# A memory-attention kernel whose hidden product is formed from the evicted keys instead of a precomputed product of weights

## The chip, the cores and the metric

The kernel runs on the 8 cores of one Trainium2 chip as one program; the cores don't exchange data. The metric is device time in microseconds of the slowest core, so each number below is of one execution, and the profile is of the core that ended last in it (core 0).

## What is computed

Four sequences of 1024 tokens with 256 features go through a memory attention and then a feed-forward layer. In the attention every token, normalised, gives keys and values for 8 heads of 128. A memory of two layers (w0, w1) per head is corrected by the gradients of every chunk of 64 tokens, and read by the queries of tokens 63 places on.

```python
kv = ss @ w_kv                       # ss: normalised tokens
...
def chunk_loss(ws, k, lrc, v):       # _mem_mlp: silu(k @ w0) @ w1
    pred = _mem_mlp(ws, k)
    return jnp.sum(jnp.mean((pred - v) ** 2, axis=-1) * lrc)
...
momentum = _assoc_scan(gm, surprise)     # surprise: minus the gradients of w0, w1 by chunk
updates = _assoc_scan(gd, momentum)
...
x = jnp.einsum('bhncd,bhnde->bhnce', q, mem_w0 + updates[0])
vals = jnp.einsum('bhncd,bhnde->bhnce', jax.nn.silu(x), mem_w1 + updates[1])
```

The values read are normalised by head, gated, multiplied with w_combine and added to the tokens. A layer norm follows, then a gated feed-forward (256 to 704 and back) whose weights and inputs are rounded to fp4 in blocks of 16, and another layer norm.

## The kernel before

**Tiling.** Each sequence is shared by two cores; a core writes 512 tokens (4 tiles of 128), but its gradients go over 8 tiles, since the memory's state at its first own token needs what came before. The 8 heads are two groups of 4, so a tile of one group is a step: 16 steps n, each of 128 tokens x 512 columns. Steps 0 to 7 are early ones (4 tiles that lie before the own tokens, first group 0, then group 1); only the weighted sum of their gradients is wanted, and it stays in PSUM. Steps 8 to 15 are the own tokens, tile by tile with both groups, r = n - 8; there each chunk's gradients run through the two scans on VectorE, GpSimd adds the start weights (W = U + w, L444), and the queries of the step before are read.

**One step.** With a1 = silu(h1), h1 = keys times w0, TensorE transposes a1 (L1272), multiplies it with w1 on top of the values, which lie negated in the same PSUM bank (prediction, L1278). VectorE makes of it the output gradient dp (L886). TensorE transposes dp (L1272), ScalarE evicts that (`turned`, L679 or L704), TensorE multiplies it with w1 transposed (L1284), and VectorE makes the hidden gradient dh1 (L1051). In early steps dp and dh1 are multiplied with the weighted a1 and keys into the gradient sums (L1308): layer 0 uses keys and dh1, layer 1 uses a1 and dp, each a step late. The next step's keys, h1 and values are projected from the tokens in the same step (L1245): six matmuls each, since tokens and weights are split in a high and a low half. ScalarE forms a1 of the next step (L605, L608: th and a), VectorE the first part of its slope (L831), GpSimd the rest (L408).

**h1 before.** It is not made from keys: the product wkm = w_k w0 is formed once, per group, from the transposed key weights (`turned_keys`, `hidden_weights`; L1207 on TensorE, L558 and L563 on ScalarE) with low halves on VectorE (L808). Group 0 of it is made before the first tokens' projection, group 1 in step 0. Then h1 is a projection by wkm like that by the key weights. Keys lie in the bank b_mix and are evicted to kk (L613) in the first two steps and in the own-token steps. In the early steps 2 to 7 ScalarE writes them straight from the bank as weighted keys, eight small instructions (L619). GpSimd weights kk of the first two steps.

**What sets the order.** Nothing is scheduled: every engine has a block of code with its instructions in program order, and semaphores between engines (`wait_ge` before, `then_inc` after). The order in `pe`, `act`, `dve` and `pool` is the one that runs. Banks are shared by hand: b_T takes the transposes of a1 and dp, b_mix the keys, the product through w1, the queries and the combined output. The combined output of step r - 1 (`combine`, L1363) is read by VectorE's residual addition (L923, semaphore dve_res), and what writes b_mix next has to wait for it. In the early steps VectorE has, besides, the fp4 rounding of the feed-forward's weights, six operations between dp and dh1 and more behind dh1 (`go(weights, 6)`); in the own-token steps it has the scans (L1018 momentum, L1031 update), the tokens' layer norm and rounding. In the own-token steps TensorE also transposes rounded weights or tokens (`turn`, L1321), which ScalarE evicts (L634).

**The start.** Tokens come in three groups of tiles (first one, then three, then five). ScalarE squares them (L541), GpSimd forms the scale, VectorE applies it (L783), TensorE transposes, ScalarE evicts (L549). The values' weights get their low halves on VectorE (L802). ScalarE's block stands, from there on, as: silu(0), keys(0), columns of the second group, squares of the third group, learning rates, then the steps.

## Time and profile before

| what | value |
|---|---|
| median of the runs shown | 322.1 us (2 runs, 321.63 to 322.56) |
| the profiled execution's own time | 321.9 us |
| its span, first to last instruction on core 0 | 320.1 us |
| spans of the eight cores | 314.5 to 320.1 us |
| mean granted TensorE clock of the cores | 0.959 to 0.977 |

The span is that of the slowest core; the execution's own time is 1.8 us longer. A clock of 1.00 is TensorE's full speed, 0.50 its lower level. PE stands for TensorE's matmuls, PEld for its weight loads (which run beside them), DVE for VectorE, ACT for ScalarE, POOL for GpSimd. In a timeline the last bracket gives how long the engine had been idle, and who ended that; instructions of one kind that follow one another are one row with a count, and a duration reaches to the end of the last, so that the next row can start before it. A product in f32 appears as two records, a transpose as one. Steps can be told by VectorE's dh1 (L1051).

### The profile page before, as it was taken

To read this page: it belongs to the slowest core of one execution; us is meant where nothing else is said; L and a number is where in the kernel's file an instruction comes from. 1 tells how busy PE (TensorE), PEld (TensorE's weight loads), DVE (VectorE), ACT (ScalarE), POOL (GpSimd) and SP (SyncE) were. 2 spreads that over 40 slices of the span, in tenths; PEclk is the share of its full clock that TensorE was granted. 3 is DMA by queue.
4 is the path that set the end of the run, shared out by engine and by line. 5 is a ranking of instruction groups with operands and counts; after the bars stand their busy time and mean duration, and the time that the engine had idled before them with its cause. 6 is when DMAs were issued, how large, how long until landed. Compare 5 with 4: busy or idle time off the path is not lost.

```text
span 320.1 us, 5399 instructions; the slowest of 8 cores (314.5 to 320.1 us)
## 1 busy us (share of the span) xinstructions
PE 287.6 (90%) x2009; PEld 243.5 (76%) x2009; DVE 244.0 (76%) x533; ACT 110.9 (35%) x282; POOL 159.6 (50%) x191
## 2 busy tenths in 40 slices
PE   6889986979999799979999998999999898995993
PEld 5778885969888799868788787878788886663562
DVE  2459759687999692696786988697855879989893
ACT  3466335252363130424242322324343323430220
POOL 3390647335247054184747626564544535594812
PEclk9999999889999799997999999999999999996698
DMA  5998200000000000000000000000000000000001
GB/s 150 235 281 278 80 2 0 3 0 0 2 0 0 3 0 2 0 3 0 2 0 3 0 2 0 2 0 2 1 0 2 2 0 2 1 1 2 0 0 67
DMA packets 8250, 9.04 MB, mean 28 GB/s; under 512 B 1888, under 2 KB 6688, under 8 KB 8224
## 3 DMA queue, kind: packets, MB, share of 16 engines
q1 hardware_dynamic: 8224, 8.69, 9.4%
q8 instruction: 16, 0.26, 0.4%
q14 instruction: 10, 0.08, 0.1%
HBM read 8.17 MB, written 0.52 MB: 27 GB/s over the span
## 4 chain that ended last, share of the span: by engine, by line
PE 53%; DVE 30%; POOL 6%; issue 5%; ACT 2%; DMA 2%; SPq 1%; POOLq 0%; DVEq 0%; ACTq 0%
PE bank L1245 10%; PE bank L1308 8%; PE bank L1272 5%; PE bank L1284 4%; PE bank L1565 4%; PE bank L1278 3%; PE bank L1341 3%; PE bank L1363 2%; PE bank L1392 2%; POOL vrs L424 2%; DVE qm L959 2%; PE bank L1349 2%; PE bank L1375 2%; PE bank L1321 2%; PE bank L1207 2%
## 5 line engine op out<-in xcount | busy, mean ns | idle before, releaser
L408 POOL TENSOR_TENSOR dsl<-th,dsl 128x512 f32<-128x512 f32 x16 | 21.5, 1346 | 77.1 <-DVE dsl L831 77.1
L444 POOL TENSOR_TENSOR W<-U,w 128x512 f32<-128x512 f32 x32 | 41.2, 1288 | 21.2 <-DVE U L1031 21.2
L1031 DVE SCALAR_TENSOR_TENSOR U<-U,gates,mom 128x256 f32<-128x256 f32 x64 | 32.8, 552 | 0.0
L1245 PE MATMUL bank<-wkv_high,cur_high 128*128 128x512 f32 x64 | 28.1, 438 | 1.9 <-DVE cur_low L813 1.0
L1018 DVE SCALAR_TENSOR_TENSOR mom<-mom,gates,bank 128x256 f32<-128x256 f32 x64 | 27.6, 471 | 0.8 <-PE bank L1375 0.8
L1245 PE MATMUL bank<-wkv_high,cur_low 128*128 128x512 f32 x64 | 25.3, 395 | 0.0
L1245 PE MATMUL bank<-wkv_low,cur_high 128*128 128x512 f32 x64 | 25.2, 395 | 0.0
L1392 PE MATMUL bank<-wgu,raw_gate 128*128 128x320 f32 (+1 forms) x64 | 23.2, 511 | 0.0
L1051 DVE SCALAR_TENSOR_TENSOR dh<-dsl,bank 128x512 f32<-128x512 f32 x12 | 8.2, 686 | 15.3 <-PE bank L1284 14.2
L1392 PEld LDWEIGHTS bank<-wgu,raw_gate 128*128 128x128 f32 x64 | 12.9, 212 | 7.5 <-issue 3.1
L1272 PE MATMUL bank<-ident,dp 128*128 128x128 f32 x64 | 10.4, 287 | 8.7 <-DVE dp L886 8.7
L1278 PE MATMUL bank<-w,turned 128*128 128x128 f32 x128 | 18.0, 286 | 0.0
L1278 PEld LDWEIGHTS bank<-w,turned 128*128 128x128 f32 x128 | 16.9, 200 | 1.1 <-ACT turned L667 0.3
L1284 PE MATMUL bank<-w1T,turned 128*128 128x128 f32 x128 | 17.5, 280 | 0.0
L1272 PEld LDWEIGHTS bank<-ident,dp 128*128 128x128 f32 x64 | 7.7, 145 | 12.1 <-DVE dp L886 11.0
L1329 PE MATMUL bank<-yT,wq 128*128 128x128 f32 x128 | 16.3, 280 | 0.0
L667 ACT ACTIVATE turned<-bank 128x512 f32<-128x512 f32 x8 | 4.8, 600 | 33.2 <-PE bank L1272 33.2
L1284 PEld LDWEIGHTS bank<-w1T,turned 128*128 128x128 f32 x128 | 16.0, 196 | 0.1
L1341 PE MATMUL bank<-qT,W 128*128 128x64 f32 x128 | 15.4, 272 | 0.7 <-POOL W L444 0.7
L1341 PEld LDWEIGHTS bank<-qT,W 128*128 128x128 f32 x128 | 15.1, 192 | 1.0 <-POOL W L444 0.9
L1245 PE MATMUL bank<-wkm_high,cur_high 128*128 128x512 f32 x32 | 13.9, 435 | 2.0 <-issue 2.0
L1329 PEld LDWEIGHTS bank<-yT,wq 128*128 128x128 f32 x128 | 14.9, 192 | 0.8
(210 smaller groups left out, 755.6 us busy)
## 6 DMA issues: line engine op xcount, KB each, us to landing
W<-L_attn_w_kv SPq DMA_DIRECT2D x2, 512.0 KB, 7.7
mom<-L_attn_w_combine SPq DMA_DIRECT2D x1, 1024.0 KB, 14.7
wq<-L_attn_w_q SPq DMA_DIRECT2D x1, 1024.0 KB, 15.7
raw_down<-L_ffn_w_down SPq DMA_DIRECT2D x1, 704.0 KB, 11.6
raw_gate<-L_ffn_w_gate SPq DMA_DIRECT2D x1, 640.0 KB, 9.6
raw_up<-L_ffn_w_up SPq DMA_DIRECT2D x1, 640.0 KB, 9.8
W<-L_attn_w_kv SPq DMA_DIRECT2D x2, 256.0 KB, 3.5
wgu<-window SPq DMA_DIRECT2D x1, 512.0 KB, 6.5
```

The lines of the kernel that those rows point to most:

```text
L408: nc.gpsimd.tensor_tensor(dsl[:, :], th[:, :], dsl[:, :], ALU.subtract).then_inc(pool_ds, 1)
L444: nc.gpsimd.tensor_tensor(W_v[:, h:h + 2, c, :], u, w01[:, None, :].broadcast_to([P, 2, 2 * DH]), ALU.add).then_inc(pool_W, 1)
L1018: nc.vector.scalar_tensor_tensor(out=mom_v[:, h, :], in0=mom_v[:, h, :], scalar=gates_v[:, h, chunk:chunk + 1], in1=dW_bank[pair][c][:, e ...
L1031: nc.vector.scalar_tensor_tensor(out=u_new, in0=u_old, scalar=gates_v[:, H + h, chunk:chunk + 1], in1=mom_v[:, h, :], op0=ALU.mult, op1=AL ...
L1245: ins = mm(dst[:, :], cur_v[load % 2][x][:, k, :], w[y][:, k, c0:c0 + GW], start=(k == 0 and j == 0), stop=(stop and k == KD - 1 and j == ...
L1272: ins = tr(b_T[:, h * DH:(h + 1) * DH], src[:, h * DH:(h + 1) * DH], ident[:, :])
L1278: ins = mm(b_pred[:, hs], turned[:, hs], w01[:, DH:2 * DH], start=False, stop=(h == HPG - 1))
L1284: ins = mm(b_mix[:, hs], turned[:, hs], w1T[:, :], start=True, stop=True)
L1308: ins = mm(sum_bank[s][pair][:, (2 * e + layer) * DH:(2 * e + layer + 1) * DH], left[:, s, hs], right[:, hs], start=(i == 0 and layer == 0 ...
L1329: ins = mm(b_mix[:, h * DH:(h + 1) * DH], wq_v[:, k, c0:c0 + DH], yT_v[:, k, col:col + P], start=(k == 0), stop=(k == KD - 1))
L1341: ins = mm(b_x[:, q], W_v[:, hg * HPG + h, c, 0:DH], qT[hg][:, q], start=True, stop=True)
L1392: ins = mm(dst[:, 0:c1 - c0], xT[j][:, k, :], wgu[:, k, part * I_FF + c0:part * I_FF + c1], start=(k == 0), stop=(k == KD - 1))
```

## The change

wkm, its preparation on three engines and its low halves go. Keys are now evicted to kk in every step (half scale, as before); TensorE transposes kk into b_T (`keys_columns`), ScalarE evicts that with scale 2.0 to `turned_k`, and h1 is four f32 matmuls of `turned_k` with w0. The weighted keys of the early steps are formed from kk in SBUF, in two halves of four instructions that ScalarE issues in different steps. kk of steps 2 and 3 may be written only when GpSimd has read that of steps 0 and 1 (pool_kw). The instructions of a step stand in a new order on TensorE and ScalarE; VectorE loses two instructions of low halves per group and one of half weights, SP a wait ahead of its load of the own tokens (the keys' low halves, for which it also waits, remain). The diff, cut to the core:

```diff
-            sp.wait_ge(prep_pe, HG * KD)
...
-                act.wait_ge(wkm_pe, hg * KD + k + 1)
-                nc.scalar.activation(wkm_v[0][:, k, hg * GW:(hg + 1) * GW], prep_bank[hg][k][:, :], ACT.Copy,
-                                     scale=sg[:, k:k + 1]).then_inc(wkm_high, 1)
...
-            turned_keys(0, 0)
-            turned_keys(0, 1)
             token_squares(0)
-            act.wait_ge(sg_in, 16)
-            hidden_weights(0, 0)
             first_columns()
-            hidden_weights(0, 1)
             token_squares(1)
...
             def keys(n):
                 act.wait_ge(pe_k, n + 1)
-                if n < EARLY or n >= N0:
-                    nc.scalar.activation(kk[n % 2][:, :], b_mix[:, :], ACT.Copy, scale=0.5).then_inc(act_k, 1)
-                    return
+                if 2 <= n < 2 + EARLY:
+                    act.wait_ge(pool_kw, 2 * (n - 1))
+                nc.scalar.activation(kk[n % 2][:, :], b_mix[:, :], ACT.Copy, scale=0.5).then_inc(act_k, 1)
+
+            def keys_columns(n):
+                act.wait_ge(pe_kT, n + 1)
+                nc.scalar.activation(turned_k[:, :], b_T[:, :], ACT.Copy, scale=2.0).then_inc(act_kT, 1)
+
+            def weighted_keys(n, s):
+                act.wait_ge(act_k, n + 1)
                 i, hg = tile_of(n), group_of(n)
-                for s in range(2):
-                    for h in range(HPG):
-                        hs = slice(h * DH, (h + 1) * DH)
-                        ins = nc.scalar.activation(kk_w[n % 3][:, s, hs], b_mix[:, hs], ACT.Copy,
-                                                   scale=hw_v[:, i, s, hg * HPG + h:hg * HPG + h + 1])
-                ins.then_inc(act_k, 1)
+                for h in range(HPG):
+                    hs = slice(h * DH, (h + 1) * DH)
+                    ins = nc.scalar.activation(kk_w[n % 3][:, s, hs], kk[n % 2][:, hs], ACT.Copy,
+                                               scale=tw_v[:, i, s, hg * HPG + h:hg * HPG + h + 1])
+                ins.then_inc(act_kw, 1)
...
-            silu(0)
             keys(0)
             columns(*XGROUPS[1])
+            keys_columns(0)
+            silu(0)
             token_squares(2)
             rates_before()
             turned_w1()
                 if n == 0:
                     gates_before()
                     columns(*XGROUPS[2])
-                if n + 1 == EARLY:
-                    act.wait_ge(weights_set, 6)
                 keys(n + 1)
-                silu(n + 1)
-                if n == 0:
-                    for k in range(KD):
-                        turned_keys(1, k)
+                if n >= EARLY:
+                    weighted_keys(n, 1)
+                keys_columns(n + 1)
                 act.wait_ge(pe_dpT, n + 1)
                 nc.scalar.activation(turned[:, :], b_T[:, :], ACT.Copy).then_inc(act_dpT, 1)
-                if n == 0:
-                    for k in range(KD):
-                        hidden_weights(1, k)
+                silu(n + 1)
+                if n + 1 == EARLY:
+                    act.wait_ge(weights_set, 4)
+                if EARLY <= n + 1 < N0:
+                    weighted_keys(n + 1, 0)
...
                 if n < LAST:
-                    silu(n + 1)
+                    keys(n + 1)
+                else:
+                    queries(r)
                 if (n, 0) in TURNS:
                     turn((n, 0))
                 if n < LAST:
-                    keys(n + 1)
-                else:
-                    queries(r)
+                    keys_columns(n + 1)
                 act.wait_ge(pe_dpT, n + 1)
                 nc.scalar.activation(turned[:, :], b_T[:, :], ACT.Copy).then_inc(act_dpT, 1)
                 if r >= 1:
                     retrieve_x(r - 1)
+                if n < LAST:
+                    silu(n + 1)
...
-            def hidden_weights_low(hg, k):
-                dve.wait_ge(wkm_high, hg * KD + k + 1)
-                c = slice(hg * GW, (hg + 1) * GW)
-                nc.vector.scalar_tensor_tensor(out=wkm_v[1][:, k, c], in0=prep_bank[hg][k][:, :], scalar=sg[:, k:k + 1],
-                                               in1=wkm_v[0][:, k, c].bitcast(F32), op0=ALU.mult, op1=ALU.subtract).then_inc(wkm_low, 1)
...
-            for k in range(KD):
-                hidden_weights_low(0, k)
...
-            def hidden_weights(hg, k):
-
-                pe.wait_ge(wkT_set, hg * KD + k + 1)
-                for h in range(HPG):
-                    ins = mm(prep_bank[hg][k][:, h * DH:(h + 1) * DH], wkT_v[:, k, hg * HPG + h, :], w01[:, 0:DH], start=True, stop=True)
-                ins.then_inc(wkm_pe, 1)
...
+            def keys_columns(n):
+                pe.wait_ge(act_k, n + 1)
+                transpose_heads(kk[n % 2]).then_inc(pe_kT, 1)
+
             def h1(n):
                 if n > 0:
                     pe.wait_ge(act_th, n)
-                if n in (0, PRE):
-                    pe.wait_ge(wkm_low, KD * (group_of(n) + 1))
                 if n >= N0 + 2:
                     pe.wait_ge(dve_m, 8 * (n - N0) - 10)
-                project(b_h1, n, wkm_v, group_of(n) * GW).then_inc(pe_h1, 1)
+                pe.wait_ge(act_kT, n + 1)
+                for h in range(HPG):
+                    hs = slice(h * DH, (h + 1) * DH)
+                    ins = mm(b_h1[:, hs], turned_k[:, hs], w01[:, 0:DH], start=True, stop=True)
+                ins.then_inc(pe_h1, 1)
...
             for _ in range(WARM_UP):
                 tr(b_logits[:, 0:P], ident[:, :], ident[:, :])
-            for k in range(KD):
-                pe.wait_ge(k_in[k], 16)
-                turned_keys(0, k)
-            pe.wait_ge(w0_in, 16)
-            for k in range(KD):
-                hidden_weights(0, k)
             tokens_to_columns(*XGROUPS[0])
             keys(0)
-            h1(0)
 
             pe.wait_ge(yT_set, 1)
             tokens_to_columns(*XGROUPS[1])
+            keys_columns(0)
             values(0)
+            pe.wait_ge(w0_in, 16)
+            h1(0)
...
                     pe.wait_ge(const_set, CONSTS)
...
-                h1(n + 1)
...
-                    pe.wait_ge(yT_set, XT)
-                    pe.wait_ge(k_last_in, 16)
-                    for k in range(KD):
-                        turned_keys(1, k)
...
+                    pe.wait_ge(sums_out, CPT)
+                if n >= 1:
+                    gradient_sums(n - 1, 0)
                 pe.wait_ge(dve_dp, n + 1)
+                pe.wait_ge(act_kT, n + 2)
                 transpose_heads(dp[n % 2]).then_inc(pe_dpT, 1)
+                h1(n + 1)
                 if n == 0:
                     for t in range(PRE + OWN // 2, T):
                         logits(t)
-                    for k in range(KD):
-                        hidden_weights(1, k)
-                if n >= 1:
-                    if n == 1:
-
-                        pe.wait_ge(sums_out, CPT)
-                    gradient_sums(n - 1, 0)
                 pe.wait_ge(act_dpT, n + 1)
-                pe.wait_ge(act_k, n + 2)
...
                 transpose_heads(a1[n % 2]).then_inc(pe_a1T, 1)
+                if r >= 2:
+                    pe.wait_ge(dve_res, r - 1)
+                if r == 0:
+                    pe.wait_ge(dve_dh1, n)
                 if n < LAST:
-                    h1(n + 1)
+                    keys(n + 1)
+                else:
+                    queries(n)
                 pe.wait_ge(act_a1T, n + 1)
                 if (n, 0) in TURNS:
                     turn((n, 0))
                 prediction()
-                if r >= 2:
-                    pe.wait_ge(dve_res, r - 1)
-                if n < LAST:
-                    keys(n + 1)
-                else:
-                    queries(n)
-                pe.wait_ge(dve_dp, n + 1)
                 if (n, 0) in TURNS:
                     pe.wait_ge(turn_act, turned_before((n, 0)) + 1)
+                if n < LAST:
+                    keys_columns(n + 1)
+                if r >= 1:
+                    pe.wait_ge(dve_m, 8 * r)
+                    retrieve_x(r - 1)
+                pe.wait_ge(dve_dp, n + 1)
+                if n < LAST:
+                    pe.wait_ge(act_kT, n + 2)
                 transpose_heads(dp[n % 2]).then_inc(pe_dpT, 1)
-                if r >= 1:
-                    retrieve_x(r - 1)
+                if n < LAST:
+                    h1(n + 1)
                 if r == 0:
                     values(n + 1)
                 pe.wait_ge(act_dpT, n + 1)
-                if n < LAST:
-                    pe.wait_ge(act_k, n + 2)
-                else:
+                if n == LAST:
                     pe.wait_ge(act_q, r + 1)
                 back_through_w1()
```

TensorE in an early step (step 3 of the program), before: from the prediction to the product through w1. wkm is the product of weights, cur the tokens' columns, "turned" the transposed a1 or dp, W the memory that holds the weighted keys, dh the hidden gradient.

```order
L1278 MATMUL bank<-w,turned 128x128 x4
L1245 MATMUL bank<-wkm_high,cur_high 128x512
L1245 MATMUL bank<-wkm_low,cur_high 128x512
L1245 MATMUL bank<-wkm_high,cur_low 128x512
L1245 MATMUL bank<-wkm_high,cur_high 128x512
L1245 MATMUL bank<-wkm_low,cur_high 128x512
L1245 MATMUL bank<-wkm_high,cur_low 128x512
L1272 MATMUL bank<-ident,dp 128x128 x4
L1308 MATMUL bank<-dh,W 128x128 x8
L1284 MATMUL bank<-w1T,turned 128x128 x4
```

The same place now; kk are the keys, turned_k their evicted transposes.

```order
L1246 MATMUL bank<-w,turned 128x128 x4
L1240 MATMUL bank<-ident,kk 128x128 x4
L1276 MATMUL bank<-dh,W 128x128 x8
L1240 MATMUL bank<-ident,dp 128x128 x4
L1223 MATMUL bank<-w,turned_k 128x128 x4
L1252 MATMUL bank<-w1T,turned 128x128 x4
```

Six matmuls are replaced by four transposes and four products; the products stand behind dp's transposes, and the sums of layer 0 ahead of them.

TensorE in an own-token step with a turn (step 10), before: from the transposes of a1. wkv are the weights of the keys, raw_gate is a piece of the rounded feed-forward weights.

```order
L1272 MATMUL bank<-ident,a_0 128x128 x4
L1245 MATMUL bank<-wkm_high,cur_high 128x512
L1245 MATMUL bank<-wkm_low,cur_high 128x512
L1245 MATMUL bank<-wkm_high,cur_low 128x512
L1245 MATMUL bank<-wkm_high,cur_high 128x512
L1245 MATMUL bank<-wkm_low,cur_high 128x512
L1245 MATMUL bank<-wkm_high,cur_low 128x512
L1321 MATMUL bank<-ident,raw_gate 128x128 x3
L1321 MATMUL bank<-ident,raw_gate 128x64
L1278 MATMUL bank<-w,turned 128x128 x4
L1245 MATMUL bank<-wkv_high,cur_high 128x512
L1245 MATMUL bank<-wkv_low,cur_high 128x512
```

The same place now; qT are the queries of the step before, W the memory weights that they read.

```order
L1240 MATMUL bank<-ident,a_0 128x128 x4
L1207 MATMUL bank<-wkv_high,cur_high 128x512
L1207 MATMUL bank<-wkv_low,cur_high 128x512
L1207 MATMUL bank<-wkv_high,cur_low 128x512
L1207 MATMUL bank<-wkv_high,cur_high 128x512
L1207 MATMUL bank<-wkv_low,cur_high 128x512
L1207 MATMUL bank<-wkv_high,cur_low 128x512
L1289 MATMUL bank<-ident,raw_gate 128x128 x3
L1289 MATMUL bank<-ident,raw_gate 128x64
L1246 MATMUL bank<-w,turned 128x128 x4
L1240 MATMUL bank<-ident,kk 128x128 x4
L1309 MATMUL bank<-qT,W 128x64 x8
```

The keys moved ahead of the turn and the prediction, and the queries' first product ahead of dp's transposes.

ScalarE at the start, before: yT are the tokens' columns, wgu the tokens themselves, th and a_0 the two parts of step 0's silu.

```order
L541 ACTIVATE wd,ssq<-wgu 128x256 x3
L549 ACTIVATE yT<-bank 128x2x128
L605 ACTIVATE a_0<-bank 128x512
L608 ACTIVATE th<-bank 128x512
L613 ACTIVATE kk<-bank 128x512
L549 ACTIVATE yT<-bank 128x2x128 x3
L541 ACTIVATE wd,ssq<-wgu 128x256 x4
```

The same place now.

```order
L535 ACTIVATE wd,ssq<-wgu 128x256 x3
L543 ACTIVATE yT<-bank 128x2x128
L593 ACTIVATE kk<-bank 128x512
L543 ACTIVATE yT<-bank 128x2x128 x3
L597 ACTIVATE turned_k<-bank 128x512
L584 ACTIVATE a_0<-bank 128x512
L587 ACTIVATE th<-bank 128x512
L535 ACTIVATE wd,ssq<-wgu 128x256 x4
```

The keys' eviction comes ahead of the silu, whose input is now made from them; the squares of the last tokens (the row with x4) stay behind the silu, which stands behind one eviction more.

## Rows read from the trace of the kernel before

**Rows 1.** The page, part 1: busy us, share of span, instructions.

```profile
PE 287.6 (90%) x2009; PEld 243.5 (76%) x2009; DVE 244.0 (76%) x533; ACT 110.9 (35%) x282; POOL 159.6 (50%) x191
```

**Rows 2.** Timeline of VectorE and ScalarE, 15 to 25.6 us.

```profile
16.02 1.42 DVE L802 SCALAR_TENSOR_TENSOR wkv_low<-W,minus_sg,wkv_high 128x512 fp32r<-128x512 f32 x2
...
17.73 0.46 ACT L541 ACTIVATE wd<-wgu 128x256 f32<-128x256 f32 x1
...
21.50 3.11 DVE L783 TENSOR_SCALAR wgu<-wgu,rstd 128x256 f32<-128x256 f32 x5 [0.37 <-POOL rstd L384]
...
24.73 0.69 DVE L886 TENSOR_TENSOR dp<-bank,lrg 128x512 f32<-128x512 f32 x1
```

**Rows 3.** Waits of VectorE, 40 to 125 us: us in total, times, longest.

```profile
DVE sq L1051 <- PE bank L1284: 6.9, 4, 3.1
DVE dh L1051 <- PE bank L1284: 5.1, 3, 2.6
```

**Rows 4.** Timeline of TensorE, steps 1 and 2.

```profile
41.63 0.66 PE L1272 MATMUL bank<-ident,dp 128*128 128x128 f32 x4 [0.91 <-DVE dp L886]
42.12 1.95 PE L1308 MATMUL bank<-dh,W 128*128 128x128 f32 x16
...
47.98 0.60 PE L1272 MATMUL bank<-ident,a 128*128 128x128 f32 x4
48.34 0.48 PE L1245 MATMUL bank<-wkv_high,cur_high 128*128 128x512 f32 x1
...
49.82 1.05 PE L1278 MATMUL bank<-w,turned 128*128 128x128 f32 x8
50.63 0.48 PE L1245 MATMUL bank<-wkm_high,cur_high 128*128 128x512 f32 x1
...
54.73 0.66 PE L1272 MATMUL bank<-ident,dp 128*128 128x128 f32 x4 [2.45 <-DVE dp L886]
55.23 3.49 PE L1308 MATMUL bank<-sq,W 128*128 128x128 f32 x16
```

**Rows 5.** Windows: shares of PE, PEld, DVE, ACT, POOL; PEclk, DMA, GB/s.

```profile
56.00:57.00 1.00, 1.00 (x6) 1.00 (x6) 0.88 (x2) 1.00 (x4) 0.00 (x0) 0.50 0.00 0
70.00:71.00 1.00, 1.00 (x7) 1.00 (x7) 0.93 (x3) 0.86 (x2) 0.00 (x0) 0.50 0.00 0
```

**Rows 6.** Timeline of VectorE: dh1 of steps 1 and 2.

```profile
45.00 0.69 DVE L1051 SCALAR_TENSOR_TENSOR sq<-dsl,bank 128x512 f32<-128x512 f32 x1 [3.11 <-PE bank L1284]
...
59.73 0.69 DVE L1051 SCALAR_TENSOR_TENSOR dh<-dsl,bank 128x512 f32<-128x512 f32 x1 [2.12 <-PE bank L1284]
```

**Rows 7.** Groups by line and shape: busy us, mean ns; idle before.

```profile
L613 ACT ACTIVATE kk<-bank 128x512 f32<-128x512 f32 x10 | 6.0, 599 | 10.2 <-PE bank L1245 10.2
...
L1207 PE MATMUL bank<-w,U 128*128 128x128 f32 x32 | 5.8, 354 | 1.2 <-DMA w<-L_attn_mem_w 1.2
...
L808 DVE SCALAR_TENSOR_TENSOR wkm_low<-bank,sg,wkm_high 128x512 fp32r<-128x512 f32 x4 | 2.8, 741 | 0.0
```

**Rows 8.** Timeline of TensorE and GpSimd, steps 8 and 9.

```profile
143.04 0.47 PE L1245 MATMUL bank<-wkm_high,cur_high 128*128 128x512 f32 x1 [2.02 <-issue]
...
146.29 1.27 POOL L444 TENSOR_TENSOR W<-U,w 128x512 f32<-128x512 f32 x1 [0.76 <-DVE U L1031]
```

**Rows 9.** Timeline of four engines, first part of steps 11 and 15.

```profile
179.46 0.60 PE L1272 MATMUL bank<-ident,a 128*128 128x128 f32 x4
...
180.32 0.41 DVE L923 TENSOR_TENSOR x<-bank,x 128x256 f32<-128x256 f32 x1
...
182.47 0.80 ACT L634 ACTIVATE wgu<-bank 128x128 f32<-128x128 f32 x4
...
182.53 1.28 POOL L444 TENSOR_TENSOR W<-U,w 128x512 f32<-128x512 f32 x1 [0.76 <-DVE U L1031]
...
250.71 0.60 PE L1272 MATMUL bank<-ident,a 128*128 128x128 f32 x4
...
251.37 0.41 DVE L923 TENSOR_TENSOR x<-bank,x 128x256 f32<-128x256 f32 x1
```

32 lines of the change are left out of this document (6 added, 26 removed).

## The prediction

> **What bounds the kernel now.** I read the page first, then the groups by line, then the timeline of single steps, engine by engine, and last the waits. The page has TensorE busy for nine tenths of the span and VectorE for three quarters [rows 1]: one looks for the stages in which one of them waits for the other. There are three.
>
> Start, until the first output gradient: a chain of small things. The values' low halves are written at 16.02 to 17.44, the squares of the last five token tiles start at 17.73, those tiles are normalised from 21.50, and the first dp, queued behind them on VectorE, starts at 24.73 [rows 2].
>
> Steps 0 to 7 (the chunks before the own tokens): VectorE is full of weight quantisation and waits at one place only, between dp and dh1, for the product through w1: 6.9 + 5.1 = 12.0 us [rows 3], of which 3.1 in step 1, so 8.9 in steps 2 to 7. TensorE waits for dp: 0.91 us in step 1, 2.45 in step 2 [rows 4]. After 0.91 the gradient sums of layer 0, sixteen matmuls in the trace, take 1.95; after 2.45 they take 3.49 [rows 4], at a granted clock of 0.50, the 1.2 GHz level [rows 5]. Step 2's dh1 stood 2.12 us idle for that [rows 6].
>
> Steps 8 to 15 (own tokens; between the a1 transposes of steps 11 and 15 lie 250.71 - 179.46 = 71.3 us, 17.8 a step [rows 9]): TensorE sets most of a step, then a chain through ScalarE, VectorE and GpSimd (norm, turn, combine, residual) leads into the next.
>
> **What the new form of h1 costs on TensorE.** Keys and old h1 are six matmuls each: 48.34 to 49.82, 1.48 us. The new h1 is four transposes like those at 47.98 (0.36) and four f32 products like the prediction's (49.82 to 50.63, 0.81) [rows 4]: 1.17. It saves 0.31 per step, 5.0 in sixteen, where TensorE is the limit. The preparation goes too: 5.8 us of products of weights and 2.8 us of low halves on VectorE, half of each in step 0 [rows 7]. ScalarE gets two evictions of 0.60 more per step [rows 7] and is a third busy [rows 1].
>
> **Term by term, against the profiled execution** (321.9 us: span 320.1 and 1.8 around it; the median shown is 322.1).
>
> *Start to the dh1 of step 1, which is at 45.00 [rows 6]: +1.3.* TensorE now has values(0) ahead of h1(0). Values need the low halves; with ScalarE rid of the preparation I put their end 1 us earlier, 16.4. Then 1.5 of values, 0.8 of h1, 0.2 to the reader, two evictions of 0.6: the last tokens' squares, which stand behind them in ScalarE's queue, start at 20.4 and not 17.73, 2.7 later. All behind follows: the rest's normalisation, dp(0), the gates. On VectorE's way to dh1(1), 1.4 us of low halves is gone: +1.3. Bounds: -1 if what TensorE gains in step 0 also shortens VectorE's waits there; +3.5 if TensorE, which has little to do before 16 us, runs these matmuls at half clock (2.3 more), or if keys(2) must wait for GpSimd to have read kk_0.
>
> *Steps 2 to 7: -6.5.* Between dp and the product through w1 stood the sums of layer 0; now they come ahead of dp (those of layer 1 stay at the step's end), and dp's transposes are followed by h1 and the product. The sums' 42.12 to 43.90, 1.78, become h1's 0.81, which runs beside the eviction of dp's transposes (0.60): that path is about 1.0 shorter. Ahead of dp, TensorE loses the old h1 (1.48) and gains the key transposes and the sums, 0.36 + 1.78 = 2.14, so its gap of 2.45 shrinks by 0.67 to 1.8 only. That lies between 0.91, which left the clock alone, and 2.45, which did not, so the clock may still fall, as it did in steps 2 and 3 (a window inside each [rows 5]); a fall then hits dp's transposes, h1 and the product, some 1.1 on the path in place of the sums' 3.49 - 1.95 = 1.5. Where it doesn't fall, VectorE's own operations end last and its wait goes. I take the 8.9 less one fall, 1.1, and less 1.3 in step 7, whose prediction TensorE itself makes late: 6.5. Bounds: -8.9 (all of it) and -3 (three falls at 1.5, one more than these, and step 7: 8.9 - 4.5 - 1.3 = 3.1).
>
> The Trainium skill (TensorE: Matmul & The Clock Gate, Part 1: The HAM clock gate) says that the throttled state is the default and activity lifts it; the trace agrees with two levels, 3.49 against 1.95 us. By that rule alone the sparse new start would run at half clock, the upper bound of the first term.
>
> *Step 8: +1.0.* ScalarE holds two evictions of momentum ahead of kk(9). From the start of the a1 transposes: keys end at 0.36 + 1.48 = 1.84, the prediction at 2.65; a1's turn, the two moments and kk leave ScalarE at 0.36 + 4 x 0.60 and some 0.3 of handing over, 3.05 by estimate. So the key transposes wait 0.4, and dp's, which use the same bank, another 0.85 for its eviction (0.60 and 0.25 of handing over); less 0.31. Bounds 0 and +1.5.
>
> *Step 9: -0.5.* A stall of 2.02 ahead of h1(10) goes [rows 8]. But the read-out's first product now stands ahead of dp's transposes and waits for W, ready at 146.29 + 1.27 [rows 8]. About 1.6 is won, and 1.1 given back if those new gaps cost clock. Bounds -1.6 and +1.
>
> *Steps 10 to 15: +5.0.* Keys now come first, into b_mix, where the step before left its combined output: they wait for the residual. In step 11 the a1 transposes end at 179.46 + 0.36 = 179.82, the residual at 180.32 + 0.41 = 180.73: 0.91 idle. In step 15 it is 250.71 + 0.36 = 251.07 against 251.37 + 0.41 = 251.78: 0.71 [rows 9]. These two and the four between take 0.8 each, 4.9 in six. The residual is third in VectorE's queue behind low half and scan, so it comes no earlier if TensorE does. Before, 2.3 us of h1 and prediction hid it. Then the key transposes wait for kk (0.60) and the turned weights' eviction (0.80 in one piece [rows 9]), 1.65 us behind the keys, while TensorE has 1.24 to do: 0.4 lost, which eats the 0.31. The read-out, now ahead of dp's transposes, needs GpSimd's last W, 182.53 + 1.28 = 183.81 in step 11 [rows 9], and half of its sixteen small matmuls (0.9, by the sums' 1.78) follow: 184.7. dp ends by then too: 180.73 + 1.48 of keys + 0.36 of turn + 0.81 + 0.69 and some 0.6 of handing over = 184.7. So it costs nothing or a tenth. In step 15 the queries come ahead of the prediction: 0.1 more. Behind the waiting keys stand prediction, dp and everything of the step, and in steps 11, 13 and 15 VectorE's token work starts from dp. Bounds: +2 (only the residual's own 0.41 less overlap is exposed) and +7 (each step as step 11, and 0.2 of the other wait).
>
> Sum: 1.3 - 6.5 + 1 - 0.5 + 5 = +0.3. The tail behind step 15 is untouched. 321.9 + 0.3 = 322.2, say 322: no change that a measurement of this kernel could tell from none, which is about 2%, 6.4 us. Its own range is 317 to 327.
>
> **Rivals.**
>
> *TensorE is the bound throughout: 314.* Nine tenths busy speaks for it [rows 1]. Then all that it no longer does counts: 5.0 of h1 and the half of the preparation that lies in step 0, 2.9: 321.9 - 7.9 = 314. Against it: VectorE ends last in steps 2 to 7, and TensorE's new waits for the residual stand in the steps where it is fullest. It would also come out so if the first stage gave all of its 8.9 and the residual cost only 2.
>
> *The clock falls in the own-token steps: 334.* Steps 10 to 15 have had full clock. They get a gap of 0.9 and one of 0.4 each. If that is enough, each runs some matmuls at half clock, as behind the 2.45: 3.49 - 1.95 = 1.5, and more on the path as prediction, read-out and products follow, 1.9 in all: 6 x 1.9 = 11.4, so 322.2 + 11.4 = 333.6. It decides from the point at which a gap under 1 us takes the clock down. Against it: 0.91 us ahead of step 1 did not [rows 4]. For it: two gaps close together have not been tried here. The Trainium skill (TensorE: Matmul & The Clock Gate, A second HAM failure mode: psum-queue depth-cycling) tells of just such frequent short idles that make the clock swing; no row here shows it below 1 us.
>
> *The change doesn't shorten dp to dh1: 328.* If kk's eviction, weighting and the second eviction hold dp's transposes back in steps 2 to 7 (ScalarE has 0.6, four small ones and 0.6 between keys and h1), the first stage gives 1 in place of 6.5: 322.2 + 5.5 = 327.7. Against it: prediction and sums keep TensorE for 2.6 us in that time.
>
> **Chances.** Forecast 0.58; 314 has 0.20; 334 has 0.13; 328 has 0.09. Faster by over 2% (below 315.7): most of the first rival, 0.17, and the forecast's low end, 0.03: 0.20. Slower by over 2% (above 328.5): the clock, 0.13, half of the last case, 0.05, and the forecast's high end with what the start could add, 0.02: 0.20. Within 2%: 0.60. The lower bounds add up to -1 - 8.9 + 0 - 1.6 + 2 = -9.5, the upper to 3.5 - 3 + 1.5 + 1 + 7 = +10: 312.4 to 331.9. Not all ends come at once, so the range is 314 to 330.
>
> **What would show it.** Right: dp(0) some 2.5 us later than 24.73; VectorE's wait ahead of dh1 nearly gone in steps 2 to 6, and the gradient sums at 1.95 each time; in steps 10 to 15 keys that wait 0.7 to 0.9 for the residual's addition, and steps longer by that much. Wrong: steps 2 to 7 still with half clock; own-token steps no longer than 18 us, or longer by over 1.5; a first dp as early as before.

## Result and the profile after

The changed kernel takes 328.35 us (median; before in the same comparisons 322.16), a ratio of 1.0214 with a 95% interval of 1.0173 to 1.0256: slower by some 6.5 us, where 322 and no measurable change were forecast. The ratio is worked out without the executions that ran longer with some cores at a lower clock, so it isn't the quotient of the two medians. The profiled execution took 329.1 us; its cores' spans are 320.7 to 327.3 (before 314.5 to 320.1). Core 0, 326.5 us, is read here beside core 0 of before, 320.1.

Cutting both spans at VectorE's dh1 shows where the 6.4 us lie:

| core 0 | before | after | difference | forecast |
|---|---|---|---|---|
| start to dh1 of step 1 | 45.0 | 52.7 | +7.7 | +1.3 |
| steps 2 to 7 | 76.5 | 69.3 | -7.2 | -6.5 |
| step 8 | 14.0 | 15.0 | +1.0 | +1.0 |
| step 9 | 16.9 | 16.9 | 0.0 | -0.5 |
| steps 10 to 15 | 105.9 | 111.1 | +5.2 | +5.0 |
| behind step 15 | 61.8 | 61.6 | -0.2 | 0 |

One line is far off: the start. Page, part 1 (of core 4, the slowest; it answers to [rows 1]), and VectorE's waits in core 0 from 47 to 130 us (they answer to [rows 3]):

```profile
PE 284.7 (87%) x2057; PEld 243.1 (74%) x2057; DVE 241.3 (74%) x528; ACT 119.7 (37%) x296; POOL 158.0 (48%) x191
```

```profile
DVE sq L1027 <- PE bank L1252: 6.1, 3, 4.4
DVE U L1021 <- PE bank L1276: 5.5, 1, 5.5
```

VectorE's 12.0 us of waiting for the product through w1 are 6.1 in all, of which 4.4 is step 1's alone; in steps 2 to 7 it has gone from 8.9 to 1.7, in two of them. The second row is the copy of the sums behind step 7.

TensorE at the start of core 0 (start, duration, engine, line, operation, idle before):

```profile
10.19 0.77 PE L1207 MATMUL bank<-wkv_high,cur_high 128*128 128x512 f32 x1 [1.03 <-DVE cur_low L794]
10.76 0.63 PE L1207 MATMUL bank<-wkv_low,cur_high 128*128 128x512 f32 x1
...
16.89 0.78 PE L1207 MATMUL bank<-wkv_high,cur_high 128*128 128x512 f32 x1
...
19.60 1.06 PE L1223 MATMUL bank<-w,turned_k 128*128 128x128 f32 x8
...
27.02 0.64 PE L1169 MATMUL bank<-ident,wgu 128*128 128x128 f32 x4 [1.21 <-DVE wgu L770]
28.03 0.96 PE L1169 MATMUL bank<-ident,wgu 128*128 128x128 f32 x6 [0.37 <-DVE wgu L770]
29.88 1.11 PE L1240 MATMUL bank<-ident,kk 128*128 128x128 f32 x4 [0.88 <-ACT kk L593]
```

and the granted clock (PEclk, the third number from the end) ahead of those gaps and behind them:

```profile
20.00:26.00 6.00, 5.81 (x45) 5.00 (x44) 1.41 (x3) 4.18 (x17) 2.06 (x3) 1.00 0.98 280
30.00:36.00 6.00, 6.00 (x30) 6.00 (x30) 5.46 (x26) 2.01 (x4) 0.00 (x0) 0.50 0.14 57
```

Three idle stretches of 1.21, 0.37 and 0.88 us within 4 us, and from 30 to 43 us the granted clock is 0.50, the 1.2 GHz level, with TensorE busy all the time: the gates' matmuls, h1, the product through w1 and the values of step 0 take nearly twice as long. Before, the trace lists no idle time of TensorE on core 0 between 18 and 40 us. All eight cores now have these three gaps. On seven of them the clock falls behind the gaps, for 6.8 to 17 us; only core 4 keeps its clock there, and loses as much in step 1 in another way. A longer fall goes with a larger loss: from dp of step 0 to dh1 of step 1 it is 20.9 and 20.7 us on cores 2 and 7, which have the shortest falls, 24.1 on core 0 and 25.5 on core 6, which has the longest; before, 20.2 to 20.6 on all cores. VectorE and ScalarE of core 0 (they answer to [rows 2]):

```profile
25.42 3.07 DVE L770 TENSOR_SCALAR wgu<-wgu,rstd 128x256 f32<-128x256 f32 x5 [2.77 <-POOL rstd L378]
...
28.62 0.69 DVE L862 TENSOR_TENSOR dp<-bank,lrg 128x512 f32<-128x512 f32 x1
```

```profile
21.67 0.42 ACT L535 ACTIVATE wd<-wgu 128x256 f32<-128x256 f32 x1
```

The squares start at 21.67 (17.73 before) and dp of step 0 at 28.62 (24.73): 3.9 later, where 2.7 was worked out. On the way to the squares, values(0) takes 2.71 us from its start to that of h1(0) (16.89 to 19.60), not the 1.5 of the prediction's term.

The own-token steps on TensorE, here the start of step 12 (they answer to [rows 9]; the residual of this step ends at 201.21 + 0.41 = 201.62):

```profile
200.49 0.60 PE L1240 MATMUL bank<-ident,a 128*128 128x128 f32 x4
201.68 0.50 PE L1207 MATMUL bank<-wkv_high,cur_high 128*128 128x512 f32 x1 [0.59 <-DVE x L899]
...
203.40 1.06 PE L1246 MATMUL bank<-w,turned 128*128 128x128 f32 x8
204.37 0.66 PE L1240 MATMUL bank<-ident,kk 128*128 128x128 f32 x4
204.87 1.90 PE L1309 MATMUL bank<-qT,W 128*128 128x64 f32 x16
...
207.04 1.06 PE L1223 MATMUL bank<-w,turned_k 128*128 128x128 f32 x8
207.93 1.12 PE L1252 MATMUL bank<-w1T,turned 128*128 128x128 f32 x8
```

```profile
201.21 0.41 DVE L899 TENSOR_TENSOR x<-bank,x 128x256 f32<-128x256 f32 x1
```

The same place before (core 0):

```profile
197.51 0.60 PE L1272 MATMUL bank<-ident,a 128*128 128x128 f32 x4
197.86 0.48 PE L1245 MATMUL bank<-wkm_high,cur_high 128*128 128x512 f32 x1
...
199.34 0.38 PE L1321 MATMUL bank<-ident,raw_gate 128*128 128x128 f32 x2
199.56 1.05 PE L1278 MATMUL bank<-w,turned 128*128 128x128 f32 x8
200.37 0.48 PE L1245 MATMUL bank<-wkv_high,cur_high 128*128 128x512 f32 x1
```

The keys wait for the residual as forecast: from the start of the a1 transposes to that of the keys it is 1.19 us, where old h1 followed after 0.35.

### The profile page after: what moved, and what is told of

It reads as the page before. It is cut to its first block, busy times and chain, and to the rows that moved or that the text cites. A ratio compares the mean times of both kernels' runs of the same rounds, so it can differ in the third digit from the quotient of the medians.

```text
span 327.3 us, 5500 instructions; the slowest of 8 cores (320.7 to 327.3 us)
## 1 busy us (share of the span) xinstructions
PE 284.7 (87%) x2057; PEld 243.1 (74%) x2057; DVE 241.3 (74%) x528; ACT 119.7 (37%) x296; POOL 158.0 (48%) x191
## 4 chain that ended last, share of the span: by engine, by line
PE 37%; DVE 35%; issue 11%; POOL 9%; ACT 3%; DMA 2%; SPq 1%; POOLq 0%; DVEq 0%; ACTq 0%
PE bank L1207 7%; PE bank L1276 5%; DVE U L1007 4%; PE bank L1523 4%; PE bank L1223 3%; PE bank L1252 3%; DVE mom L994 3%; PE bank L1240 3%; PE bank L1309 3%; DMA W<-L_attn_w_kv 2%; PE bank L1360 2%; PE bank L1246 2%; POOL vrs L418 2%; DVE qm L935 2%; PE bank L1317 2%
## 5 line engine op out<-in xcount | busy, mean ns | idle before, releaser
L1207 PE MATMUL bank<-wkv_high,cur_high 128*128 128x512 f32 x64 | 29.5, 461 | 4.1 <-DVE x L899 3.0
L1207 PE MATMUL bank<-wkv_low,cur_high 128*128 128x512 f32 x64 | 26.5, 413 | 0.0
L1207 PE MATMUL bank<-wkv_high,cur_low 128*128 128x512 f32 x64 | 26.2, 410 | 0.0
L1360 PE MATMUL bank<-wgu,raw_gate 128*128 128x320 f32 (+1 forms) x64 | 23.2, 510 | 0.0
L1252 PE MATMUL bank<-w1T,turned 128*128 128x128 f32 x128 | 18.6, 291 | 0.7 <-ACT turned L689 0.7
L1223 PE MATMUL bank<-w,turned_k 128*128 128x128 f32 x128 | 18.8, 295 | 0.0
L862 DVE TENSOR_TENSOR dp<-bank,lrg 128x512 f32<-128x512 f32 x16 | 10.9, 681 | 10.4 <-PE bank L1246 10.3
L1207 PEld LDWEIGHTS bank<-wkv_high,cur_high 128*128 128x128 f32 x64 | 12.8, 200 | 7.2 <-DVE x L899 4.2
L1223 PEld LDWEIGHTS bank<-w,turned_k 128*128 128x128 f32 x128 | 17.6, 212 | 0.2
L812 DVE SCALAR_TENSOR_TENSOR dsl<-th,a 128x512 f32<-128x512 f32 x16 | 11.9, 745 | 7.5 <-ACT th L587 5.9
L1246 PEld LDWEIGHTS bank<-w,turned 128*128 128x128 f32 x128 | 16.1, 191 | 1.1 <-ACT turned L653 0.3
L1297 PE MATMUL bank<-yT,wq 128*128 128x128 f32 x128 | 16.4, 281 | 0.5 <-DVE x L899 0.5
## 6 DMA issues: line engine op xcount, KB each, us to landing
mom<-L_attn_w_combine SPq DMA_DIRECT2D x1, 1024.0 KB, 13.9
```

What stands on the lines that cost most here:

```text
L1207: ins = mm(dst[:, :], cur_v[load % 2][x][:, k, :], w[y][:, k, c0:c0 + GW], start=(k == 0 and j == 0), stop=(stop and k == KD - 1 and j == ...
L1223: ins = mm(b_h1[:, hs], turned_k[:, hs], w01[:, 0:DH], start=True, stop=True)
L1246: ins = mm(b_pred[:, hs], turned[:, hs], w01[:, DH:2 * DH], start=False, stop=(h == HPG - 1))
L1252: ins = mm(b_mix[:, hs], turned[:, hs], w1T[:, :], start=True, stop=True)
L1297: ins = mm(b_mix[:, h * DH:(h + 1) * DH], wq_v[:, k, c0:c0 + DH], yT_v[:, k, col:col + P], start=(k == 0), stop=(k == KD - 1))
L1360: ins = mm(dst[:, 0:c1 - c0], xT[j][:, k, :], wgu[:, k, part * I_FF + c0:part * I_FF + c1], start=(k == 0), stop=(k == KD - 1))
```

## Experiments

All ratios are to the kernel before on the same chip. The table gives, for each run's profiled execution, medians over the eight cores, in us, worked out from the starts of dp and dh1 in VectorE's timeline: dp of step 0, from it to dh1 of step 0, on to dp of step 1, on to dh1 of step 1, then dh1 to dh1 over steps 2 to 7, step 8, steps 10 to 15.

| run | ratio (95%) | dp(0) | to dh1(0) | to dp(1) | to dh1(1) | 2-7 | 8 | 10-15 |
|---|---|---|---|---|---|---|---|---|
| before | 1 | 24.4 | 8.6 | 7.8 | 4.1 | 73.2 | 14.0 | 105.9 |
| changed | 1.0214 (1.0173-1.0256) | 28.3 | 9.3 | 8.4 | 5.6 | 69.2 | 15.0 | 111.1 |
| e1 | 1.0244 (1.0194-1.0293) | 27.5 | 8.7 | 6.7 | 5.7 | 69.2 | 15.0 | 111.1 |
| e2 | 1.0203 (1.0162-1.0244) | 27.2 | 8.2 | 5.7 | 9.3 | 69.3 | 15.0 | 111.1 |
| e3 | 1.0182 (1.0149-1.0215) | 27.8 | 8.2 | 5.7 | 9.6 | 69.2 | 15.0 | 111.1 |
| e4 | 0.9928 (0.9876-0.998) | 24.2 | 8.6 | 7.8 | 5.4 | 70.7 | 14.0 | 105.9 |
| e5 | 1.0183 (1.011-1.0256) | 27.9 | 9.9 | 8.0 | 5.7 | 69.2 | 15.0 | 111.1 |
| e6 | 1.0126 (1.0078-1.0174) | 28.0 | 9.9 | 5.7 | 7.0 | 69.3 | 15.0 | 111.1 |
| e7 | 1.0214 (1.0142-1.0285) | 27.8 | 9.2 | 7.4 | 5.5 | 69.2 | 14.0 | 110.3 |
| e8 | 1.0087 (1.0047-1.0128) | 27.9 | 9.8 | 5.7 | 7.0 | 69.2 | 14.0 | 110.3 |
| e9 | 1.0114 (1.0042-1.0186) | 25.5 | 8.2 | 5.7 | 9.3 | 69.2 | 15.0 | 111.0 |
| e10 | 1.025 (1.0171-1.0329) | 28.0 | 9.2 | 8.4 | 5.2 | 69.2 | 15.0 | 111.2 |
| e11 | 0.9897 (0.9835-0.996) | 24.3 | 8.2 | 5.7 | 5.0 | 69.2 | 14.0 | 107.6 |
| e12 | 0.984 (0.9786-0.9894) | 24.4 | 8.5 | 7.7 | 4.1 | 70.7 | 14.0 | 105.9 |
| e13 | 1.0209 (1.0148-1.0271) | 27.8 | 9.9 | 8.1 | 5.7 | 69.2 | 15.0 | 111.1 |
| e14 | 1.0119 (1.0075-1.0163) | 27.9 | 8.2 | 5.7 | 6.1 | 69.2 | 15.0 | 111.1 |
| e15 | 1.0027 (0.9986-1.0069) | 24.9 | 8.2 | 5.7 | 5.0 | 69.2 | 15.0 | 111.1 |

### The clock at the start: e1, e2, e3

e1 gives TensorE work where the preparation was, e2 fills the gaps of step 0 with transposes whose results nobody reads (dummies), e3 does both:

```diff
+            for _ in range(18):
+                tr(b_logits[:, 0:P], ident[:, :], ident[:, :])
             tokens_to_columns(*XGROUPS[0])
             keys(0)
+            for _ in range(12):
+                tr(b_logits[:, 0:P], ident[:, :], ident[:, :])
...
+                    for _ in range(13):
+                        tr(b_T[:, 0:P], ident[:, :], ident[:, :])
                     tokens_to_columns(*XGROUPS[2])
+                    for _ in range(9):
+                        tr(b_T[:, 0:P], ident[:, :], ident[:, :])
                 keys_columns(n + 1)
```

> The changed kernel with 18 more dummy transposes ahead of the first tokens and 12 behind the first keys, where the removed preparation and the old h1 kept TensorE busy. Theory A (the loss at the start is TensorE's clock, cold at the start and halved again by the gaps of step 0): keys(0) and values(0) at a pitch of 0.23 instead of 0.43 us, dp of step 0 some 1.5 us earlier, but the gaps of step 0 stay, so the half clock there stays: about 326.5. Rival B (the loss is the order: values ahead of h1, the last tokens' squares later): 328, with matmuls that are quicker and wait.

> The changed kernel with 13 and 9 dummy transposes in step 0, in the gaps of 1.21 and 0.88 us ahead of the last tokens' transposes and of the key transposes. Theory A: the half clock of step 0 (some 13 us of it on core 0) goes, dh1 of step 1 comes 5 to 6 us earlier, about 322.5 in all. Rival B: the gaps are only waits, and the time stays at 328 or goes up by the dummies, 329.

> Both edits together. Theory A: 321, as predicted for the change, since the first term would then be what was forecast (+1.3). Rival B: 328.

Theory A missed as a forecast of the time, in all three. e1 has the matmuls of keys(0) at 0.39 us and not 0.63 on core 0, and at 0.39 to 0.40 on three more cores, but no gain: its dp of step 0, at 27.5, lies within the 27.2 to 28.3 of the runs whose start is that of the changed kernel. e2 did what it was to do in step 0: from its dp to the next dp it takes 8.2 + 5.7 and not 9.3 + 8.4, 3.8 less. But dh1 of step 1 then comes 9.3 us behind its dp and not 5.6: nearly all is given back at once. ScalarE and TensorE of e2 in step 1 of core 0 show to whom:

```profile
42.88 0.60 ACT L593 ACTIVATE kk<-bank 128x512 f32<-128x512 f32 x1 [3.83 <-POOL W L409]
```

```profile
43.53 0.66 PE L1240 MATMUL bank<-ident,kk 128*128 128x128 f32 x4 [2.83 <-ACT kk L593]
```

kk of step 2 may not be written until GpSimd has weighted kk of step 0, and GpSimd does that behind the slope of step 1, so behind dh1 of step 0. TensorE stands 2.83 us, and from 45 to 51 us its granted clock is 0.50. A second cause had lain under the first; core 4 of the changed kernel, whose clock held in step 0, takes 9.6 us there.

### Whether GpSimd's hold on kk is that second cause: e5, e6, then e13, e14

e5 moves GpSimd's weighting of kk_0 ahead of the slope of step 1; e6 adds the dummies of e2.

```diff
-                slope(n + 1)
                 if n == 0:
                     pool.wait_ge(weights_set, 4)
-                if n < EARLY:
+                    pool.wait_ge(act_k, 1)
+                    weighted(kk_w[0], kk[0][:, :], 0, pool_kw)
+                slope(n + 1)
+                if 0 < n < EARLY:
```

> The changed kernel with one move on GpSimd: it weights kk of step 0 ahead of the slope of step 1 and not behind it, so that the eviction of kk for step 2 need not wait for it. Theory C (step 1 has two causes that hide each other, TensorE's half clock behind the gaps of step 0 and ScalarE's wait for GpSimd's weighting): alone it helps only the cores whose clock held in step 0, by some 4 us; the slowest core, where the clock fell, gains 0 to 1: about 327.5. Theory A (clock alone): no change, 328.3. If the wait for GpSimd alone is the cause: 324.

> The same move together with the 22 dummy transposes in the gaps of step 0. Theory C: dh1 of step 1 follows dp of step 1 by 4.5 to 5.5 us instead of 8 to 9.6, and the time is about 323. Theory A alone: as with the dummies alone, 327 to 328.

e5 alone brought nothing that can be told from the changed kernel, as theory C says; e6 brought the last stretch from 9.3 (e2) to 7.0 but the first from 8.2 to 9.9, and some 326 us where 323 was expected. The reason is on VectorE (core 0 of e6); the same operations take 0.88 us in the changed kernel:

```profile
33.68 2.55 DVE L775 TENSOR_SCALAR wkv_high<-x,sg 128x512 fp32r<-128x512 f32 x2
```

```profile
33.72 2.22 POOL L409 TENSOR_TENSOR W<-kk,token_weight 128x512 f32<-128x512 f32 x2 [6.15 <-DVE token_weight L837]
```

The moved work ran beside VectorE's split of the key weights, which took three times as long, so e6 left the question open. e13 takes the hold away with two more buffers instead; e14 adds the dummies of e2.

```diff
+        kk_first = [sb(f"kk_first_{j}", GW) for j in range(2)]
+        def kk_of(n):
+            return kk_first[n] if n < 2 else kk[n % 2]
...
-                if 2 <= n < 2 + EARLY:
-                    act.wait_ge(pool_kw, 2 * (n - 1))
```

> The changed kernel with two more buffers for kk of steps 0 and 1 and no wait for GpSimd ahead of kk of steps 2 and 3. Theory C: where the clock fell in step 0, GpSimd is done by then and nothing is won, so the slowest cores stay and so does the time, 327.5 to 328.5; on cores whose clock held, dh1 of step 1 follows its dp by 5.5 us and not 9.5. If the wait for GpSimd were the cause by itself: 324.

> The same with the 22 dummy transposes in the gaps of step 0. Theory C: 8.2 us from dp to dh1 in step 0, 5.7 to the next dp, 5.5 to its dh1, so dh1 of step 1 at 47 and not at 51.8: about 324. Rival: dh1 of step 1 still at 50, 327.

Both came as theory C has it in the main. e13 alone: 1.0209, nothing; on the one core whose clock held in step 0, dh1 of step 1 follows its dp by 7.05 us, less than 9.5 but not the 5.5 expected. e14: dh1 of step 1 at 47.3 (median of the cores; 47 expected, 51.8 in the changed kernel), ratio 1.0119, some 326 us where 324 was expected. From dp of step 0 to dh1 of step 1 the median core takes 23.8 us in the changed kernel, 23.2 without the fall of the clock in step 0 (e2), 23.8 without the hold (e13) and 20.0 without both (e14). So clock and hold are two causes, each hidden by the other: neither can be seen by taking it away alone.

### Where the late dp of step 0 and the gaps come from, and the sums of step 1: e9, e10, e15

```diff
             keys_columns(0)
+            token_squares(2)
             silu(0)
-            token_squares(2)
...
                     gates_before()
-                    columns(*XGROUPS[2])
                 keys(n + 1)
+                if n == 0:
+                    columns(*XGROUPS[2])
```

> The changed kernel with two moves on ScalarE: at the start the squares of the last tokens ahead of silu(0), and in step 0 the eviction of kk ahead of the evictions of the last tokens' columns. Theory B (the late squares make dp of step 0 late and leave the gaps of step 0): dp of step 0 comes 3 us earlier, near 25.5 on core 0, and the gaps ahead of the last tokens' transposes shrink; step 1 is then held by GpSimd's weighting of kk, so of the 3 us and the half clock some 3 to 4 arrive: about 324.5. Rival (the start is late by the cold clock alone): dp of step 0 stays at 28, 328.

dp of step 0 comes 2.8 us earlier (28.3 to 25.5), and the gaps are gone with it on all cores: 8.2 and 5.7, as with the dummies. The matmuls of keys(0) still take 0.63 us on core 0, while e1, with its faster keys, has the three gaps on all cores. So ScalarE's order, not the slow start, made the gaps that took the clock. The two moves weren't tried one by one; by what ended the gaps in the changed kernel, the squares account for the two that VectorE's normalisation ended, the place of kk's eviction for the third. Then 9.3 from dp(1) to dh1(1): the hold again, and 325.4 us where 324.5 was expected.

e10 puts the sums of step 1 alone back behind dp's transposes:

```diff
-                    pe.wait_ge(sums_out, CPT)
-                if n >= 1:
+                if n >= 2:
                     gradient_sums(n - 1, 0)
...
+                if n == 1:
+                    pe.wait_ge(sums_out, CPT)
+                    gradient_sums(0, 0)
                 pe.wait_ge(act_dpT, n + 1)
```

> The changed kernel with the gradient sums of layer 0 behind dp's transposes in step 1 alone, as before the change. Theory E (in step 1 the sums wait for VectorE's gates, which it copies behind dp, so ahead of dp's transposes they make a chain of what was side by side): dh1 of step 1 follows its dp by 4.2 us and not 5.4, 327.2 in all. Rival: no change.

The stretch fell by 0.4 and not by 1.2, and the time didn't fall. That it is so little isn't due to the half clock alone: on cores that run step 1 at full clock, it is 5.0 in e10 and 5.4 in the changed kernel. TensorE in step 1 of the changed kernel (core 0) shows the wait, and what else is new there:

```profile
48.35 2.05 PE L1276 MATMUL bank<-dh,W 128*128 128x128 f32 x16 [0.75 <-DVE gates L1041]
50.24 0.60 PE L1240 MATMUL bank<-ident,dp 128*128 128x128 f32 x4
50.68 1.06 PE L1223 MATMUL bank<-w,turned_k 128*128 128x128 f32 x8
51.57 1.11 PE L1252 MATMUL bank<-w1T,turned 128*128 128x128 f32 x8
```

The sums wait for the gates as theory E says. But h1 now stands between dp's transposes and the product (50.68 to 51.57, 0.89 us), and with the sums back behind dp's transposes, it adds to them. What the sums' place costs with old h1, the pair e4 and e12 shows, below. e15 takes all three away: buffers, ScalarE's order, sums.

> The changed kernel with the buffers, ScalarE's order at the start and the sums of step 1 behind dp's transposes; the own-token steps as the change has them. All of the start's loss should be gone: dh1 of step 1 at 44 to 45, 69.2 us for six steps, then 15 + 17 + 111 us: 321 to 322, so that the own-token steps' loss just eats what the early steps win.

1.0027 (0.9986 to 1.0069), dh1 of step 1 at 44.3 against 44.7 before, as expected. The start is repaired, and what the early steps win is about what the own-token steps lose.

### The own-token steps: e7, e8, e11

e7 puts turn and prediction ahead of the keys again, with the key transposes behind the read-out and h1 behind the product:

```diff
                 transpose_heads(a1[n % 2]).then_inc(pe_a1T, 1)
-                if r >= 2:
-                    pe.wait_ge(dve_res, r - 1)
...
                 prediction()
+                if r >= 2:
+                    pe.wait_ge(dve_res, r - 1)
...
+                if n < LAST:
+                    keys_columns(n + 1)
...
                 back_through_w1()
+                if n < LAST:
+                    h1(n + 1)
```

> The changed kernel with the own-token steps in another order on TensorE and ScalarE: turn and prediction, then the keys, dp's transposes, read-out, the key transposes, the product through w1, h1. Theory D (the 5.1 us of steps 10 to 15 come from the keys that wait for the residual, 0.84 a step): from dh1 of step 9 to that of step 15 it takes 106 us again and not 111, so 323.3. Rival: the two evictions more in the chain to h1 cost it wherever they stand: 111 stays, 328.

> The move on GpSimd, the dummies in step 0 and the order of the own-token steps together. C and D: 328.3 - 5 - 5 = 318. If one of them falls: 323.

Theory D fell in that form. Step 8 got its 1.0 back, but steps 10 to 15 take 110.3 and not 106, and the times missed too: 1.0214 for e7, no gain where 323.3 was expected, and 325 us for e8, above the 318 and the 323 written down for it. The wait for the residual is gone, and this stands in its place (e8, TensorE of core 0):

```profile
198.24 0.60 PE L1242 MATMUL bank<-ident,a 128*128 128x128 f32 x4
199.53 0.44 PE L1291 MATMUL bank<-ident,raw_gate 128*128 128x128 f32 x2 [0.69 <-ACT turned L679]
```

Whichever comes first, keys or prediction, has a chain to wait for: the residual or a1's eviction. Old h1 stood ahead of both and waited for neither (its matmuls in step 12 of before are listed without idle time). e11 therefore puts the a1 transposes inside the combine, so that its last part runs beside the eviction, on top of e7 and e15:

```diff
                     if x == 1:
                         pe.wait_ge(dve_vlow, r + 1)
+                        if between is not None:
+                            pe.wait_ge(act_a1, between + 1)
+                            transpose_heads(a1[between % 2]).then_inc(pe_a1T, 1)
```

> The changed kernel with both of these, two more buffers for kk of steps 0 and 1 (so that no eviction waits for GpSimd), the order of the own-token steps tried before, and in these the transposes of a1 inside the combine, between its second and third part, where its eviction has work to hide behind. B, C, D and E together: dh1 of step 1 at 46, 69 us for six steps, from dh1 of step 9 to that of step 15 some 106 (a gap of 0.7 filled six times): about 317. If filling the gap does not help, 321.

The same place in e11 (TensorE of core 0):

```profile
190.37 0.60 PE L1244 MATMUL bank<-ident,a 128*128 128x128 f32 x4
190.72 0.72 PE L1338 MATMUL bank<-wc_high,vT_low 128*128 128x256 f32 x4
191.66 0.44 PE L1293 MATMUL bank<-ident,raw_gate 128*128 128x128 f32 x2 [0.21 <-ACT turned L681]
```

The wait is 0.21 and steps 10 to 15 take 107.6; the ratio is 0.9897 (0.9835 to 0.996), so the repaired change beats the kernel before by about 1%. The expected 106 and 317 us were not reached (about 319). Filling the wait gave 2.7 of the 5.2 us that these steps had lost, e7 the 0.8 ahead of that; what the rest is, no run here shows.

### One part of the change alone: e4, e12

The kernel before, with the sums of layer 0 ahead of dp in steps 1 to 7 (e4) or 2 to 7 (e12, whose new lines these are; e4 has `n >= 1`, and the wait for the gates moves along with the sums):

```diff
+                if n >= 2:
+                    gradient_sums(n - 1, 0)
                 pe.wait_ge(dve_dp, n + 1)
```

> The kernel before with one thing of the change: in steps 1 to 7 the gradient sums of layer 0 stand ahead of the wait for dp and not behind dp's transposes. If the order alone gives what steps 2 to 7 won (7 us on core 0), this runs in about 315.5. Rival: the win needs the new h1, whose eight small matmuls replace the six wide ones ahead of dp; then the sums are late for dp here, and it stays between 320 and 323.

> The kernel before with the sums of layer 0 ahead of dp in steps 2 to 7 only, so without what it cost in step 1 (1.3 us) when it was moved in all seven: 318.5, some 1.2 below that run. If step 1 was not the price: as that run, 319.8.

Steps 2 to 7 take 70.7 on all cores with old h1, with no half clock in them, against 71.6 to 76.5 before, core by core. So on the median core the order gives 2.5 us and new h1 1.4 more. e4 came out between the two forecasts, at some 319.5 us: 7 us was the gain of core 0, whose clock had fallen in three of these steps. Between e4 and e12 only step 1 differs: 5.4 against 4.1 us from dp to dh1. Here TensorE has to wait for the gates (e4, core 0):

```profile
42.25 2.05 PE L1308 MATMUL bank<-dh,W 128*128 128x128 f32 x16 [1.20 <-DVE gates L1065]
```

e12 has the lowest ratio of all, 0.984 (0.9786 to 0.9894), 317.3 us where 318.5 was expected: the move of the sums was the gain in this change.

## Why the prediction was wrong, by its own steps

- **Start to dh1 of step 1, +1.3 (bounds -1 and +3.5): the step that failed.** It measured +7.7 on core 0, far beyond its upper bound: 3.9 up to dp of step 0, where 2.7 was worked out, and 3.8 from there to dh1 of step 1, where 1.4 was to be won.
  - Up to dp of step 0 the mechanism was right: the squares come later and all behind them follows, and ScalarE's order takes 2.8 of it back (e9). The size was not: values(0) took 2.71 us and not 1.5, slow matmuls that the prediction had put into its upper bound. Besides, its terms from 16.4 on add up to 20.1 and not 20.4, so by its own rows the delay was 2.4.
  - Behind dp of step 0 the prediction had no price for what the late squares do to TensorE. On core 0 step 0 has grown by 2.5 us (16.2 to 18.7 from dp to dp), at half clock behind three gaps; without the fall of the clock that stretch takes 13.9 (e2, e9). GpSimd's hold on kk stood in the upper bound, joined by "or" with the slow matmuls of the start. It exists as well, but shows only where the clock holds in step 0 (e2, e9, core 4), so removing the fall alone wins nothing (e2).
  - Step 1 has grown by 1.3 on core 0 (4.1 to 5.4 from dp to dh1), and no term of the sum was for it. The sums, moved ahead of dp, wait there for gates that VectorE copies behind dp. With old h1 that costs 1.3 (e4 against e12), in the changed kernel 0.4 (e10); the other 0.9 is new h1, now between dp's transposes and the product (0.89). Both were weighed for steps 2 to 7 and not for the one step in which the sums have another wait.
- **Steps 2 to 7, -6.5: right in size, -7.2.** The clock held in all six steps where one fall was allowed for; before, it had fallen in three of them on core 0, in step 6 too (granted 0.50 at 107 to 109 us), which the prediction's rows left out. Against the median core the gain is 4.0, since the falls of before differ by core; that the size fits so well is in part the luck of core 0.
- **Step 8, +1.0: right, +1.0.** e7 takes 1.0 back. **Step 9, -0.5:** 0.0 on core 0, within its bounds.
- **Steps 10 to 15, +5.0: right in size (+5.2), half right in cause.** The keys wait for the residual as told. But the saved 0.31 a step is not there: around step 12 key transposes and h1 take 0.50 + 0.89 = 1.39 beside 1.48 of old h1, and the prediction 0.97 beside 0.81. And the loss is not the residual's as such (e7): the likeliest reading, borne out in part by e11, is that 1.48 us of matmuls are gone which covered whichever wait came next.
- **The rivals.** TensorE as the bound throughout, 314: no. The clock falling in the own-token steps, 334: no, granted at 1.00 from 154 to 264 us of core 0 in spite of gaps of 0.5 to 0.8 us there. dp to dh1 not shortened in steps 2 to 7, 328: no; the time came out near it for another reason.

The signs that the prediction named for being right mostly came: a later first dp, VectorE's wait in steps 2 to 7 down from 8.9 to 1.7, keys that wait for the residual. None of them looked at steps 0 and 1 behind the first dp, where the loss was.

The Trainium skill (TensorE: Matmul & The Clock Gate, Part 1: The HAM clock gate) says that the throttled state is the default and that activity lifts it. The trace agrees in the durations of core 0: one of the keys' matmuls takes 0.63 us at a start without the preparation, and took 0.39 before. But a start with other work in its place (e1) brings no gain in time; it was the fall in step 0, behind the gaps, that mattered, together with the hold.

## What to carry to other kernels

A stretch of matmuls that waits for nothing when its turn comes can be worth more than its time: it covers the waits of others, and a shorter replacement that hangs on a chain can cost more than it saves. A delay early in a queue is to be followed on to the engines that then stand idle: here 3.9 us of delay opened gaps that cost core 0 another 2.5. When a group of instructions with a wait is moved ahead, price its wait in each step in which it occurs, the first above all. Two waits on one chain hide each other: an experiment that removes one and shows nothing has not cleared it.
